# Linear attention and expert-choice FFN on one core: accumulator zeros and the second x1 copy written from the chip during selection, accumulators merged in small steps, gate on the features-major layout

## The chip, the cores and the metric

The kernel runs on one core of a Trainium2 chip. The metric is device microseconds of one execution. Before the change three runs took 751.9, 754.59 and 756.48 us, median 754.59. One execution was profiled.

## The reference

Two layers in a row, over 16 sequences of 512 tokens (T = 8192) with 128 features:

```python
q, k, v = x @ wq_w + wq_b, x @ wk_w + wk_b, x @ wv_w + wv_b       # 16 heads of 8
gate = sigmoid(x @ wg_w + wg_b)
q, k = feature_map(q), feature_map(k)                             # x + 1 if x > 0 else exp(x)
kv = einsum('bnhd,bnhe->bhde', k, v)
z = 1.0 / (einsum('bnhd,bhd->bnh', q, k.sum(axis=1)) + 1e-06)
out = einsum('bnhd,bhde,bnh->bnhe', q, kv, z)
x1 = layernorm(x + gate * out @ out_w + out_b)

scores = softmax(x1 @ gate_w.T).T                                 # 16 experts
w, idx = top_k(scores, 1024)                                      # each expert picks 1024 tokens
eo = ((gelu(x1[idx] @ Wg.T) * (x1[idx] @ Wu.T)) @ Wd.T) * w       # 512 hidden
flat_out = zeros.at[idx].add(eo)
y = layernorm(x1 + flat_out + shared_ffn(x1))                     # shared: 256 hidden
```

## The kernel before, in words

Each engine has one program in order, and semaphores tie them together. SP issues the plain DMAs, GpSimd (POOL) the indirect ones.

**Attention** (`attention(i, par)` on every engine, 16 steps and two more to drain) is pipelined over three sequences: step i projects sequence i, finishes sequence b = i - 1 and normalizes and routes sequence i - 2. `xT` (features on partitions) and `x` (tokens on partitions) are loaded by SP, lines 314 and 316. TensorE goes through its parts in this order: K, V, Q, G (gate), transposes of y(b), transposes of x1(i-2), kv sums, the output product (b), routing logits (i-2), numerator and denominator (i). K and G have their bias added by a matmul with `bpair` (line 1010), for which a high and a low part of both bias rows are made at the start. Q is made with features on partitions, in one 512-column product. VectorE divides (`y1`, line 685), multiplies by the gate (`y`, line 691), normalizes x1 (line 695) and then makes `kf`, `qf`, `kvks` and the residual (line 730). ScalarE takes tanh for the gate (line 532) and copies the transposed y out of PSUM (`yT`, line 536). SP then writes x1 out, twice (lines 325 and 326), and after that issues the load of the next xT. GpSimd adds the output bias to x (line 416), copies x1 to `X1` (line 419) and makes the rstd.

**Tables in HBM.** `rows[0]` and `rows[1]` hold for each token 400 floats: an accumulator (128), x1 (128), the 16 scores, another accumulator (128). The two SP writes of a step carry, beside x1, the zeros with which the accumulators 0, 1 and 2 begin. Accumulator 3 begins as shared FFN plus x1, written from `so` (line 351).

**Selection.** VectorE searches each expert's threshold by counting (line 772), TensorE adds the counts up, and between them all engines but VectorE work on the shared FFN (`shared`). SP writes the scores into both tables (line 345) and stores the shared sums. Buffer `so` is used again two steps later, when its store has landed.

**Experts** (`routed(i, par)`, 16 experts and three more steps). GpSimd gathers 8 parts of 128 tokens for expert e (line 456) into one of three buffers, `xg`: x1, the scores and, for e < 13 (`CHAINED`), the row's own accumulator, so 272 floats; VectorE then adds it to the weighted output (line 927) and GpSimd scatters the sum (line 470) to accumulator e % 4. Experts 13 to 15 multiply only (line 931), and their scatters add in HBM, into accumulator 0 (line 473), each after the one before has landed. GpSimd's order is gather 0, 1, 2, then scatter(e), gather(e + 3). TensorE makes each product in three parts (lines 1180 to 1182). SP loads weights (lines 332, 333), one expert ahead of their use.

**Merging.** Accumulator 1 is loaded to `sums` (8 pieces of 1024 floats a partition, line 358) when expert 9 has landed, accumulators 2 and 3 through two buffers, `more` (line 365), each load waiting for the add before the last. VectorE adds them (line 942) after the loop over hidden chunks of experts 13, 14 and 15: 5, 6 and 3 adds, and 2 at the end.

**End.** When the last scatter has landed, SP loads accumulator 0 into `X1` (line 383), VectorE adds `sums` and takes statistics (lines 971, 975, 980), ScalarE and VectorE normalize, SP stores (line 393).

## Time and profile before

| | |
|---|---|
| median of 3 runs | 754.59 us (751.9 to 756.48) |
| the profiled execution | 748.79 us, span 747.0 us |
| mean granted TensorE clock | 0.909 |
| TensorE matmuls busy | 580.4 us, 78% |
| VectorE busy | 567.0 us, 76% |
| GpSimd busy | 422.7 us, 57% (each indirect DMA with 0.30 us of issue more) |
| ScalarE busy | 366.2 us, 49% |
| DMA | 95.82 MB, mean 128 GB/s |

Busy shares are means over stages with different limits, so the profile is read by stage: attention to about 199 us, selection to 316, the experts with gathers, scatters and merging to 703, the end to 747. In a timeline the first number is the start, the second the time of the group (a group "x8" is eight instructions in a row), and brackets hold the idle time of the engine before it and what ended it. SPq and POOLq are the queues of those engines. A DMA's time to landing is from its issue to its semaphore.

### The profile page before, as it was taken

How to read it: one execution, taken by the hardware profiler on the slowest of the kernel's cores; microseconds unless marked ns; L12 is line 12 of the kernel's file. 1: busy time of each engine (PE TensorE's matmuls, PEld its weight loads, DVE VectorE, ACT ScalarE, POOL GpSimd, SP SyncE). 2: the span in 40 equal slices, each digit the busy share in tenths (PEclk: the TensorE clock that was granted, in tenths of full speed). 3: DMA queues.
4: the chain of work that ended last, by engine and by line, in shares of the span. 5: the costliest groups of instructions: out<-in, count | busy, mean ns of one | idle time of the engine just before them, and what ended most of it. 6: DMA issues, size and time to landing. Idle time of an engine off the chain costs nothing. (4 is left out here: it accounts for less than half of the span.)

```text
span 747.0 us, 10697 instructions
## 1 busy us (share of the span) xinstructions
PE 580.4 (78%) x3064; PEld 451.9 (60%) x3064; DVE 567.0 (76%) x1326; ACT 366.2 (49%) x671; POOL 422.7 (57%) x397
## 2 busy tenths in 40 slices
PE   6898988898487777869999999999898895764000
PEld 4687777786344545457777877777676674553000
DVE  4758677777699998678888888898685785665195
ACT  4455354453533343446666666666463562432055
POOL 2223133222344545576777777777777777745474
PEclk9999999999789999999999999999998997968555
DMA  6345654553661111164333333333329636655575
GB/s 192 101 149 153 200 170 159 171 165 122 220 79 28 29 42 29 37 188 119 123 111 120 110 104 105 113 122 110 114 70 309 191 92 189 113 104 103 105 208 159
DMA packets 113499, 95.82 MB, mean 128 GB/s; under 512 B 23602, under 2 KB 101554, under 8 KB 113460
## 3 DMA queue, kind: packets, MB, share of 16 engines
q1 hardware_dynamic: 100624, 70.62, 32.3%
q0 software_dynamic: 12544, 24.66, 13.4%
q8 instruction: 18, 0.29, 0.2%
q14 instruction: 21, 0.17, 0.1%
q10 hardware_dynamic: 292, 0.07, 0.1%
HBM read 56.01 MB, written 39.32 MB: 128 GB/s over the span
## 5 line engine op out<-in xcount | busy, mean ns | idle before, releaser
L456 POOL DMA_INDIRECT picking<-rows,idx x128 | 133.3, 1042 | 38.9 <-issue 38.9
L1180 PE MATMUL bank<-xgTh,wguh 128*128 128x512 f32 x256 | 106.6, 416 | 31.7 <-DVE wdl L867 21.1
L470 POOL DMA_INDIRECT rows<-work,idx x104 | 111.1, 1068 | 35.5 <-issue 31.4
L590 ACT ACTIVATE work<-bank 128x512 f32<-128x512 f32 x128 | 76.3, 596 | 69.9 <-PE bank L1182 68.2
L883 DVE TENSOR_TENSOR work<-work,bank 128x512 f32<-128x512 f32 x128 | 87.8, 686 | 21.1 <-PE bank L1182 4.7
L1181 PE MATMUL bank<-xgTl,wguh 128*128 128x512 f32 x256 | 103.1, 403 | 0.0
L1182 PE MATMUL bank<-xgTh,wgul 128*128 128x512 f32 x256 | 103.0, 402 | 0.0
L873 DVE TENSOR_TENSOR hTl<-work,hTh 128x512 fp32r<-128x512 f32 x128 | 88.0, 687 | 1.6
L584 ACT ACTIVATE hTh<-work 128x512 fp32r<-128x512 f32 x128 | 80.2, 627 | 14.7 <-DVE work L883 14.7
L1180 PEld LDWEIGHTS bank<-xgTh,wguh 128*128 128x128 f32 x256 | 50.1, 196 | 51.3 <-DVE wdl L867 21.5
L434 POOL TENSOR_TENSOR work<-work 128x512 f32<-128x512 f32 x30 | 41.1, 1373 | 41.0 <-ACT work L564 40.9
L422 POOL TENSOR_SCALAR work<-work 128x4 f32<-128x4 f32 x16 | 3.6, 228 | 102.6 <-DVE work L739 102.6
L1012 PE MATMUL bank<-wkvg_s,work 128*128 128x128 f32 x384 | 57.2, 305 | 0.0
L1182 PEld LDWEIGHTS bank<-xgTh,wgul 128*128 128x128 f32 x256 | 50.0, 195 | 11.4
L772 DVE TENSOR_SCALAR_CACHE_REDUCE picking<-picking,cand 128x1024 f16<-128x1024 uint16 x45 | 55.2, 1276 | 1.8 <-DVE quota L800 0.6
L473 POOL DMA_INDIRECT rows<-work,idx x24 | 42.0, 1752 | 24.6 <-DVE work L931 17.9
L1012 PEld LDWEIGHTS bank<-wkvg_s,work 128*128 128x128 f32 x384 | 50.7, 211 | 8.0 <-issue 8.0
L1181 PEld LDWEIGHTS bank<-xgTl,wguh 128*128 128x128 f32 x256 | 50.3, 197 | 8.3
L1180 PE MATMUL bank<-hTh,wdh 128*128 128x512 f32 x128 | 52.5, 410 | 0.0
L1182 PE MATMUL bank<-hTh,wdl 128*128 128x512 f32 x128 | 51.0, 398 | 0.0
L1181 PE MATMUL bank<-hTl,wdh 128*128 128x512 f32 x128 | 50.8, 397 | 0.0
L608 ACT ACTIVATE work<-bank 128x512 f32<-128x512 f32 x32 | 19.1, 597 | 53.6 <-PE bank L1182 53.6
(177 smaller groups left out, 1240.6 us busy)
## 6 DMA issues: line engine op xcount, KB each, us to landing
rows<-work SPq DMA_DIRECT2D x16, 800.0 KB, 3.7
rows<-work SPq DMA_DIRECT2D x16, 512.0 KB, 5.6
work<-in_wgu SPq DMA_DIRECT2D x16, 512.0 KB
picking<-rows SPq DMA_DIRECT2D x16, 512.0 KB, 4.3
work<-in_xT SPq DMA_DIRECT2D x16, 256.0 KB, 5.5
work<-in_x SPq DMA_DIRECT2D x16, 256.0 KB, 5.3
work<-in_wd SPq DMA_DIRECT2D x16, 256.0 KB
rows<-work SPq DMA_DIRECT2D x16, 256.0 KB, 2.3
```

Of the source, the lines that this page charges most:

```text
L456: pool.indirect_dma_start(out=xg[:, e % NXG, a, 0:width], out_offset=None, in_=rows[e % NACC // 2], in_offset=bass.IndirectOffsetOnAxis(ap ...
L470: pool.indirect_dma_start(out=rows[m // 2], out_offset=where, in_=eo[:, e % 2, a, :], in_offset=None, element_offset=WIN * (m % 2)).then_i ...
L473: pool.indirect_dma_start(out=rows[m // 2], out_offset=where, in_=eo[:, e % 2, a, :], in_offset=None, element_offset=WIN * (m % 2), comput ...
L584: act.activation(hTh[:, k % IC, k // IC * HALF:(k // IC + 1) * HALF], hraw[:, k % 2], ACT.Copy).then_inc(s_hhi, 1)
L590: act.activation(gg[:, k % 2], psGG[k % 2][:, :], ACT.Gelu).then_inc(s_gg, 1)
L772: last = dve.tensor_scalar((junk, gtm, eqm)[m][:, :], bits[:, :], cand[:, m + 1:m + 2], None, ALU.is_ge, ALU.add, accum_out=cnt[:, m:m + 1])
L873: dve.tensor_tensor(hTl[:, k % IC, part], hraw[:, k % 2], hTh[:, k % IC, part].bitcast(F32), ALU.subtract).then_inc(s_hlo, 1)
L883: dve.tensor_tensor(hraw[:, k % 2], gg[:, k % 2], psUU[k % 2][:, :], ALU.mult).then_inc(s_h, 1)
L1012: last = pe.matmul(ps[:, a * D:(a + 1) * D], xTb[:, par, a * P:(a + 1) * P], wkvg_s[:, n * D:(n + 1) * D], start=(bias is None), stop=(bia ...
L1180: pe.matmul(ps, lhs[0], rhs[0], start=first, stop=False)
L1181: pe.matmul(ps, lhs[0], rhs[1], start=False, stop=False)
L1182: return pe.matmul(ps, lhs[1], rhs[0], start=False, stop=last)
```

## The change

Four things are done.

1. In attention SP writes x1 once a step, to `rows[0]` alone (256 KB, pieces of 512 bytes). During the shared FFN of the selection stage it writes, two per step for 16 steps, 32 pieces of 512 KB: zeros from a tile of 128 floats read again and again, for accumulators 0, 1 and 2, and x1 from `X1` for `rows[1]`. The first gather waits for those of `rows[0]`, gather(3) and ScalarE's first expert step for those of `rows[1]`.
2. Experts 0 to 2 no longer gather their accumulator (144 floats instead of 272) and only multiply.
3. Accumulator 2 is merged by eight adds, one after the chunks k = 2, 4, 6 of experts 13 and 14 and k = 2, 5 of 15. Accumulator 3 is loaded to eight places that have become free (`late`) and added by eight adds behind the last expert's output. The weights of expert 13 are loaded after two of the eight loads of accumulator 1, those of 14 after all, those of 15 after two loads of accumulator 2.
4. The gate is made with features on partitions, by one 512-column product without a bias matmul; the bias goes into the tanh. y1 is transposed without the gate, and VectorE's multiply by the gate reads the transposed y1 in PSUM and writes `yT`; ScalarE's copy and the multiply ahead of the transposes are gone. On VectorE the new multiply stands behind `kf` and ahead of `qf`.

```diff
-ROW = WIN + D
 NXG = 3
 NACC = 4
 CHAINED = 13
-ADDS = {13: (0, 5), 14: (5, 11), 15: (11, 14)}
+NSTAGE = 2
+ADDS = {13: {2: 0, 4: 1, 6: 2}, 14: {2: 3, 4: 4, 6: 5}, 15: {2: 6, 5: 7}}
...
+        def carries(e):
+
+            return NACC - 1 <= e < CHAINED
+
+        def window(e):
+
+            at = ACC_AT[acc_of(e) % 2]
+            return (min(at, XAT), max(at + D, SAT + E)) if carries(e) else (XAT, SAT + E)
...
+        late = []
+        for at, n in ((picking(ST * WIN), 2), (work(), 4), (picking(2 * ST * WIN), 2)):
+            late += [at([P, FT, D]) for _ in range(n)]
...
-                    sp.dma_start(rows_tok[0][:, bass.ds((i - 2) * TPB, TPB), :], x1row[:, par]).then_inc(s_row[par], 16)
-                    sp.dma_start(rows_tok[1][:, bass.ds((i - 2) * TPB, TPB), 0:2 * D], x1row[:, par, :, 0:2 * D]).then_inc(s_row[par], 16)
+                    sp.dma_start(rows_tok[0][:, bass.ds((i - 2) * TPB, TPB), XAT:SAT], x1[:, par]).then_inc(s_row[par], 16)
...
+                if live(i):
+                    n, tiles = i // 8, slice(i % 8 * FT, i % 8 * FT + FT)
+                    none = zeros[:, :].unsqueeze(1).broadcast_to([P, FT, D])
+                    sp.dma_start(acc_tok[2 * n][:, tiles, :], none).then_inc(s_filled[n], 16)
+                    if n:
+                        sp.dma_start(rows_tok[1][:, tiles, XAT:SAT], X1[:, tiles, :]).then_inc(s_filled[n], 16)
+                    else:
+                        sp.dma_start(acc_tok[1][:, tiles, :], none).then_inc(s_filled[n], 16)
...
-            def more_load(n):
-                if n % NG == 0:
-                    sp.wait_ge(*scattered(10 + n // NG))
-                wait(sp, s_added, n - 1)
-                g = n % NG
-                sp.dma_start(more[:, n % 2], acc_tok[2 + n // NG][:, g * FT:(g + 1) * FT, :]).then_inc(s_more[n % 2], 16)
+            def more_load(g):
+                if g == 0:
+                    sp.wait_ge(*scattered(10))
+                wait(sp, s_added, g - NSTAGE + 1)
+                sp.dma_start(more[:, g % NSTAGE], acc_tok[2][:, g * FT:(g + 1) * FT, :]).then_inc(s_more[g % NSTAGE], 16)
+
+            def late_load(g):
+                if g == 0:
+                    sp.wait_ge(*scattered(11))
+                    sp.wait_ge(s_eo, 2 * 13 + 2)
+                if g == 2:
+                    sp.wait_ge(s_wlo, 3 * E)
+                if g == 6:
+                    sp.wait_ge(s_eo, 2 * 14 + 2)
+                sp.dma_start(late[g], acc_tok[3][:, g * FT:(g + 1) * FT, :]).then_inc(s_late, 16)
...
             weights(12, 0)
-            for g in range(NG):
+            for g in range(2):
                 sum_load(g)
             weights(13, 1)
-            for n in range(2):
-                more_load(n)
+            for g in range(2, NG):
+                sum_load(g)
             weights(14, 0)
+            for g in range(NSTAGE):
+                more_load(g)
             weights(15, 1)
-            for n in range(2, 2 * NG):
-                more_load(n)
+            for g in range(NSTAGE, 5):
+                more_load(g)
+            for g in range(2):
+                late_load(g)
+            for g in range(5, NG):
+                more_load(g)
+            for g in range(2, NG):
+                late_load(g)
             sp.wait_ge(*scattered(E - 1))
...
+                    pool.wait_ge(s_score_rows[1], 16 * 8)
+                    pool.wait_ge(s_filled[1], 16 * 2 * NG)
...
-                    wait(act, s_y, i - 1)
-                    act.activation(gate[:, par], psG[:, :].rearrange("p (t d) -> p t d", d=D), ACT.Tanh, scale=0.5).then_inc(s_gate, 1)
-                if live(b):
-                    wait(act, s_ytps, b + 1)
-                    wait(act, s_ops, b - 1)
-                    act.activation(yT[:, q], psYT, ACT.Copy).then_inc(s_yT, 1)
...
-                    wait(dve, s_y1, b + 1)
-                    wait(dve, s_gate, b + 1)
-                    wait(dve, s_ytps, b - 1)
-                    dve.scalar_tensor_tensor(y[:, q], gate[:, q], 1.0, y1[:, q], ALU.add, ALU.mult).then_inc(s_y, 1)
...
+                if live(b):
+                    wait(dve, s_gate, b + 1)
+                    wait(dve, s_ytps, b + 1)
+                    wait(dve, s_ops, b - 1)
+                    dve.scalar_tensor_tensor(yT[:, q], gateT_b[:, q], 1.0, psYT, ALU.add, ALU.mult).then_inc(s_yT, 1)
...
+                        if k in ADDS.get(b, {}):
+                            add_more(ADDS[b][k])
...
-                        if b < CHAINED:
-                            first = 0 if left else XSC
+                        if carries(b):
...
+            def add_late(g):
+                if g == 0:
+                    dve.wait_ge(s_late, 16 * NG)
+                dve.wait_ge(s_added, g + 1)
+                dve.tensor_tensor(sums[g], sums[g], late[g], ALU.add).then_inc(s_added, 1)
...
-            for n in range(14, 2 * NG):
-                add_more(n)
+            for g in range(NG):
+                add_late(g)
...
-                    project(psG, i, par, 2, 1).then_inc(s_gps, 1)
+                    pe.matmul(psG[:, :], wkvg_s[:, 2 * D:3 * D], xTb[:, par], start=True, stop=True).then_inc(s_gps, 1)
```

## Rows read from the trace of the kernel before

**Rows 1.** Windows view by stage: length; PE, PEld, DVE, ACT, POOL busy; PE clock; DMA.

```profile
36.65:169.99 133.34, 121.20 (x817) 100.31 (x817) 97.03 (x289) 64.29 (x120) 37.73 (x48) 0.96 0.55 168
...
199.83:315.90 116.07, 91.10 (x403) 56.08 (x402) 101.87 (x208) 44.85 (x75) 59.23 (x44) 0.95 0.23 50
...
350.65:634.76 284.11, 256.42 (x1248) 206.11 (x1247) 232.32 (x444) 167.54 (x304) 220.72 (x208) 0.96 0.45 131
634.76:702.91 68.15, 34.21 (x148) 26.92 (x146) 36.31 (x48) 19.45 (x35) 42.05 (x24) 0.78 0.54 94
...
350.00:500.00 150.00, 144.86 (x728) 116.85 (x727) 133.54 (x262) 99.09 (x180) 116.13 (x110) 1.00 0.37 113
```

**Rows 2.** Waits view, 30 to 180 us, TensorE.

```profile
PE bank L1010 <- DMA work<-in_xT: 14.2, 8, 2.1
```

**Rows 3.** Timeline of the DMA queue, one step: start us, us.

```profile
118.67 0.40 SPq L325 DMA_DIRECT2D rows<-work  x1
...
119.82 0.99 SPq L314 DMA_DIRECT2D work<-in_xT  x1
```

**Rows 4.** Timeline of GpSimd, the last experts: idle before in brackets.

```profile
633.52 0.94 POOL L456 DMA_INDIRECT picking<-rows,idx  x1 [0.30 <-issue]
...
649.42 2.37 POOL L473 DMA_INDIRECT rows<-work,idx  x1 [0.30 <-issue]
...
684.71 2.39 POOL L473 DMA_INDIRECT rows<-work,idx  x1 [7.42 <-DVE work L931]
...
699.56 1.55 POOL L473 DMA_INDIRECT rows<-work,idx  x1 [0.30 <-issue]
```

**Rows 5.** Merging adds: one line, L942 (the merging adds), all: durations ns, waits.

```profile
L942 DVE TENSOR_TENSOR work<-work,picking x10: 1217/1224/1226, 614.1 to 677.7; 128x1024 f32<-128x1024 f32 x10
...
  DMA picking<-rows: 18.6, 9
```

**Rows 6.** Timeline of VectorE, the same step.

```profile
115.60 0.28 DVE L685 TENSOR_TENSOR work<-wide,work 128x128 f32<-128x128 f32 x1
116.01 1.45 DVE L691 SCALAR_TENSOR_TENSOR work<-work 128x512 f32<-128x512 f32 x1
117.39 1.10 DVE L695 TENSOR_SCALAR work<-work 128x128 f32<-128x128 f32 x4
```

**Rows 7.** Timeline of GpSimd, the same step.

```profile
115.64 1.27 POOL L416 TENSOR_TENSOR work<-work,bo_s 128x512 f32<-128x512 f32 x1
```

**Rows 8.** Page, part 6: an issue's KB and us to landing.

```profile
rows<-work SPq DMA_DIRECT2D x16, 256.0 KB, 2.3
```

**Rows 9.** One line, L314 (the loads of xT).

```profile
DMA to landing us min/median/max: 2.6/5.5/5.9
```

**Rows 10.** Timeline of TensorE, a step at full clock.

```profile
104.03 0.50 PE L1010 MATMUL bank<-bpair,onespair 33*128 33x512 f32 x1 [2.05 <-DMA work<-in_xT]
...
106.34 1.02 PE L1025 MATMUL bank<-work,wq_s 128*128 128x512 f32 x2
107.30 0.50 PE L1010 MATMUL bank<-bpair,onespair 33*128 33x512 f32 x1
...
108.72 0.49 PE L1034 MATMUL wide<-cst,work 128*128 128x128 f32 x3
```

**Rows 11.** Timeline of TensorE, a step with a slow stretch.

```profile
125.43 0.50 PE L1010 MATMUL bank<-bpair,onespair 33*128 33x512 f32 x1 [2.00 <-DMA work<-in_xT]
...
130.36 0.49 PE L1010 MATMUL bank<-bpair,onespair 33*128 33x512 f32 x1
```

**Rows 12.** Timeline of TensorE between 292 and 295 us: 512-column products in pairs.

```profile
292.98 1.02 PE L1089 MATMUL bank<-X1T,wsgu_s 128*128 128x512 f32 x2
293.84 1.02 PE L1092 MATMUL bank<-X1T,wsgu_s 128*128 128x512 f32 x2
```

**Rows 13.** Timeline of VectorE after the last step of attention.

```profile
186.07 1.09 DVE L655 TENSOR_TENSOR picking<-picking 128x896 f32<-128x896 f32 x1
```

**Rows 14.** Page, part 2: GB/s of 40 slices of 18.7 us.

```profile
GB/s 192 101 149 153 200 170 159 171 165 122 220 79 28 29 42 29 37 188 119 123 111 120 110 104 105 113 122 110 114 70 309 191 92 189 113 104 103 105 208 159
```

More of the change, by code:

```diff
@@ L34 @@
 XSC = D + E
+XAT = D
+SAT = XAT + D
+ACC_AT = (0, SAT + E)
+ROW = 2 * D + XSC
 WIN = D + XSC
-ROW = WIN + D
 NXG = 3
@@ L176, in program @@
         x1Ts = at([P, 2, SEQ])
-        nk, kf, gate = (at([P, 2, TPB, D]) for _ in range(3))
+        nk, kf = (at([P, 2, TPB, D]) for _ in range(2))
+        gateT_b = at([P, 2, SEQ])
         v1 = at([P, 2, TPB, D + 1])
@@ L203, in program @@
         xg = at([P, NXG, ST, WIN])
-        more = at([P, 2, FT, D])
         cnt, ge = sb("cnt", [P, 3]), sb("ge", [P, 3])
@@ L278, in program @@
         s_row = [sem(f"s_row{n}") for n in range(2)]
-        s_soft, s_exp, s_score_rows = sem("s_soft"), sem("s_exp"), sem("s_score_rows")
+        s_soft, s_exp, s_score_rows = sem("s_soft"), sem("s_exp"), [sem(f"s_score_rows{n}") for n in range(2)]
         s_sgps, s_sups, s_sops = sem("s_sgps"), sem("s_sups"), sem("s_sops")
@@ L290, in program @@
         s_sums, s_added = sem("s_sums"), sem("s_added")
-        s_more = [sem(f"s_more{n}") for n in range(2)]
+        s_more = [sem(f"s_more{n}") for n in range(NSTAGE)]
+        s_filled, s_late = [sem(f"s_filled{n}") for n in range(2)], sem("s_late")
         s_trps, s_xhi, s_xlo, s_whi, s_wlo, s_eoT, s_backps = (
@@ L351, in shared @@
                     sp.dma_start(acc_tok[NACC - 1][:, bass.ds(b * TPB, TPB), :], so[:, q]).then_inc(s_accst[q], 16)
-            sweep(sp, shared, 1)
+            for i in range(NB + 1):
+                shared(i, i % 2)
             def sum_load(g):
@@ L404, in _ @@
                 pool.memset(times[:, n:n + 1], float(n)).then_inc(s_pool0, 1)
[L405 to L407 removed]
+            pool.memset(zeros[:, :], 0.0).then_inc(s_pool0, 1)
             pool.wait_ge(s_pool0, NPOOL0)
@@ L452, in gather @@
                 pool.wait_ge(s_idx, e + 1)
-                left = e < CHAINED and e % 2 == 0
-                width = WIN if e < CHAINED else XSC
+                first, last = window(e)
                 for a in range(ST):
-                    pool.indirect_dma_start(out=xg[:, e % NXG, a, 0:width], out_offset=None, in_=rows[e % NACC // 2],
+                    pool.indirect_dma_start(out=xg[:, e % NXG, a, 0:last - first], out_offset=None, in_=rows[acc_of(e) // 2 if carries(e) else 0],
                                             in_offset=bass.IndirectOffsetOnAxis(ap=idx[:, e, a:a + 1], axis=0),
-                                            element_offset=0 if left else D
-                                            ).then_inc(s_gath[e % NXG][a // HT], 16)
+                                            element_offset=first).then_inc(s_gath[e % NXG][a // HT], 16)
             def scatter(e):
@@ L499, in _ @@
             for row in (0, 32):
-                act.dma_start(brow_s[row:row + 1, 0:2 * TPB * D], brow).then_inc(s_wbias, 16)
+                act.dma_start(brow_s[row:row + 1, 0:TPB * D], brow).then_inc(s_wbias, 16)
             act.dma_start(bcol[:, :], bcols).then_inc(s_wproj, 16)
@@ L505, in _ @@
             act.wait_ge(s_pool0, NPOOL0)
-            for n in range(2):
-                for row in (0, 32):
-                    act.activation(bpair[row:row + 1, n, :], brow_s[row:row + 1, n * TPB * D:(n + 1) * TPB * D], ACT.Copy).then_inc(s_bhi, 1)
-            act.wait_ge(s_qb, 2)
+            for row in (0, 32):
+                act.activation(bpair[row:row + 1, :], brow_s[row:row + 1, 0:TPB * D], ACT.Copy).then_inc(s_bhi, 1)
+            act.wait_ge(s_qb, 3)
             def attention(i, par):
@@ L889, in routed @@
                     low(2 * IC - 1)
-                for n in range(*ADDS.get(b, (0, 0))):
-                    add_more(n)
                 if live(i):
@@ L916, in routed @@
                 if live(b):
-                    left = b < CHAINED and b % 2 == 0
-                    col = (2 * D if left else D) + b
+                    col = SAT - window(b)[0] + b
+                    first = ACC_AT[acc_of(b) % 2] - window(b)[0]
                     own = xg[:, b % NXG]
@@ L1030, in attention @@
                 if live(b):
-                    wait(pe, s_y, b + 1)
+                    wait(pe, s_y1, b + 1)
                     wait(pe, s_yT, b)
                     for a in range(TPB):
-                        last = pe.transpose(psYT[:, a * P:(a + 1) * P], y[:, q, a, :], ident)
+                        last = pe.transpose(psYT[:, a * P:(a + 1) * P], y1[:, q, a, :], ident)
                     last.then_inc(s_ytps, 1)
@@ L1222, in routed @@
                         pe.wait_ge(s_gath[c % NXG][h], 16 * HT * (c // NXG + 1))
-                        first = D if c < CHAINED and c % 2 == 0 else 0
+                        first = XAT - window(c)[0]
                         wait(pe, s_gg, (c - 1) * 2 * IC + 2 * IC - 1 + h)
```

97 lines of the change are left out of this document (49 added, 48 removed).

## The prediction

> **What bounds the kernel now.** I read the windows by stage first, then the waits, then the timelines where a wait ends last. A difference of 0.5% (3.8 us) is about what a measurement of this kernel can tell from none.
>
> In the attention stage 12 steps of the loop take 133.3 us, 11.1 each, and TensorE is busy 121.2 of them [rows 1]. So TensorE's program sets the pace. But it stands still 14.2 us in 8 steps before the first matmul of a step (L1010), until the load of xT has landed [rows 2]. That load stands in SP's queue behind the two row writes, which wait for x1: rows at 118.67, xT at 119.82 [rows 3]. In the selection stage VectorE is busy 101.9 of 116.1 us, and DMA is at 0.23 [rows 1].
>
> In the experts' stage up to 634.8 us GpSimd is busy 220.7 of 284.1 us with 208 indirect DMAs, each followed by 0.30 us of issue: 220.7 + 208 x 0.30 = 283.1, so it never waits [rows 1, 4]. GpSimd is the bound there, although TensorE is busy 90%: what VectorE or TensorE lose before 634.8 is lost anyway. After it, 68.2 us pass until the last scatter has landed, with GpSimd busy only 42.1 [rows 1]. It waits for expert 15's output (7.42 us before 684.71 [rows 4]), and likewise for expert 14's. These are late because VectorE makes its merging adds in blocks and stands 18.6 us in 9 of them until the next load has landed [rows 5].
>
> **Attention: xT.** Two writes (1312 KB) become one of 256 KB, and the zero columns leave. The gate multiply L691 (1.45 us in this step) also leaves VectorE ahead of L695 [rows 6]. But GpSimd's L416 runs 115.64 to 116.91 [rows 7], and L691 evidently waited for it; L695 now meets it instead. From y1's end at 115.9 it is held to 116.9 and ends at 118.0 instead of 118.5. Rows go out at 118.2 and xT at about 118.9, one issue (0.5 us) fewer between, in place of 119.82. A 256 KB write of just such 512-byte pieces lands in 2.3 us [rows 8]; xT took 2.6 us at the least, 5.5 at the median [rows 9]. I take 3.3 (2.3 for the write, the rest of its own queue behind it): landed at 122.2. A step without waits is (133.3 - 14.2 - 3 x 1.7)/12 = 9.5 us; this step began 9.5 + 2.0 before 125.43, at 113.9 [rows 1, 2, 11], so the load is due at 123. The wait goes: -14.2. Were it still 5.5, it would land at 124.4 and most of the wait would stay. Ends: 0 and -14.2; I take the whole, as the queue ahead is what shrank.
>
> **Attention: the gate.** K's start to gate's start is 107.30 - 104.03 = 3.27 us in one step, 130.36 - 125.43 = 4.93 in another [rows 10, 11]. The second has stretched matmuls (the granted clock of the stage is 0.96 on average [rows 1]: mostly the upper of its two levels, 2.4 GHz, and at 1.2 GHz in such stretches), 1.66 us lost. There are 4 such steps, each behind an xT wait. While TensorE is busy 144.9 of 150 us, the clock is 1.00 [rows 1], so I let these 4 go with the waits: -6.6 (ends 0 and -6.6). The gate itself: from Q's start to the first transpose 2.38 us [rows 10]. It becomes one 512-column product like Q, and such pairs follow at 0.86 us [rows 12]: about 0.95 + 0.86 + 0.1 = 1.9. Sixteen steps by 0.47: -7.5. The bias matmul, its brow half and the memsets stand before the first step; within 0.5 us, taken as 0.
>
> **Attention: yT.** ScalarE's copy goes and VectorE's multiply now writes yT from PSUM; it has the shape of the 0.7 us operations in this loop, so VectorE keeps its load (97.0 of 133.3 busy [rows 1]). It sits behind the transposes, and qf is queued behind it; qf, kvh and kvks are wanted only by the last product, two products later, so in the loop this costs 0. After the loop it stands behind the reductions L653 and L655 (1.09 each [rows 13]) on VectorE, where ScalarE was free: +0.6 (0 to 2.2). VectorE is late next, by a margin of a few tenths in a step of 9.1 us.
>
> **Selection.** Thirty-two writes of 512 KB are added from SP, two ahead of each store of so, whose wait for s_acc stays as it was. The stage has 116 us [rows 1], 7.3 per pair of writes. Where eight loads of this size stand together the DMA engines moved 309 GB/s [rows 14], so a pair takes 3.4 us. What waits for the stores (so's reuse two steps later) has that room: 0. gather(0) wants only the first half, gather(3) the second, long issued by then. If this cover is gone, every step grows (rival D).
>
> **Experts to 634.8.** Three gathers become narrower, 24 of 208 and with the same number of descriptors: 0. The first scatter starts 0.4 us sooner (one multiply per half in place of four): -0.4. The small adds move into the loops of experts 13 and 14, where GpSimd is the bound. One scatter beside an add took 2.39 us, one alone 1.55 [rows 4], so 0.84 for each add: six now stand before GpSimd's gather(15), against five of which some cost less: +2.0 (0 to +5). On SP the weights of 13 pass six sum loads, which brings them earlier; GpSimd hides that. The first late loads wait for expert 13's output and merging loads 5 to 7 stand behind them, wanted from the end of expert 14's loop on; one such wait cost 18.6/9 = 2.1 us before [rows 5], and there is room, so 0.
>
> Here a rule of the Trainium skill would speak otherwise (SBUF — State Buffer, on which ops grab the shared pair): a tensor_tensor with both inputs in SBUF takes only the read interface, and descriptor generation needs the write interface, so it should not be delayed. The rows above show a delay. By the rule the sum would be about 5 us lower.
>
> **The tail.** Scatter 13 starts at 634.8 (633.52 + 0.94 + 0.30); its last part starts at 649.42 and lands 3.4 later, 652.8: 18.1 us as before. Expert 14's output has no adds in blocks before it and is there. Scatter 14: eight parts at 1.55 + 0.30 [rows 4], 13.0 to the last, and 3.4 to land: 16.4. The eight late adds of 1.22 us [rows 5] fall here, some 3.3 parts beside them at 0.84 to 0.9: +3.0 (0 by no delay, +9.8 if they shut GpSimd out). Scatter 15: 16.4. Sum 53.9 against 68.2 [rows 1]: -14.2. An expert takes 284.1/13 = 21.9 us at GpSimd's pace [rows 1] and no more on TensorE, so with gather(15) landed near 637, expert 15's output is there by 659, while its scatter starts at 672; so GpSimd's own scatters and their landings are late next. The 44 us after that stay; its adds of sums find late adds done.
>
> **Sum**: -14.2 - 6.6 - 7.5 + 0.6 - 0.4 + 2.0 - 14.2 = -40.3 us. The profiled execution took 748.8 us (span 747.0 and 1.8 around it), so 708.5 by it; the median of the three runs is 754.6, 5.8 above, and against it I say 714.3, rounded to 714.
>
> **Rivals.**
>
> A. The attention step finds another wait: xT still lands late, or VectorE's chain, now with yT in the middle, takes its place. For it: the margin is under 1 us. Against: the queue is a fifth. Of attention only the gate's part stays: -7.5 + 0.6 - 0.4 + 2.0 - 14.2 = -19.5, 735.
>
> B. The tail does not shorten: late adds shut GpSimd out, or the late loads hold up the merging adds as before. For it: the 0.84 us per add. Against: the adds of 9.8 us fit in less than the 14.2 gained. -40.3 + 14.2 = -26.1, 728.
>
> C. The adds cost GpSimd nothing: -3.0 and -2.0 more, 709. Against it: 2.39 beside 1.55. The skill's rule above is this case.
>
> D. Slower. The 32 writes fill the queue; the stores of so come late, ScalarE waits for so's buffer, TensorE's counts stand behind it and VectorE's search waits for them. It decides from 40.3/16 = 2.5 us more per step of 7.3, that is when a pair takes 9.8 us instead of the 3.4 above. At the 5.5 us median of queued loads one after the other, with the store's 2.3, a step takes 13.3: +96, 810. Against: 309 GB/s.
>
> E. The change does not do what it says: waits go, and times stay within 0.5%, 754. TensorE at 91% in attention makes that unlikely.
>
> **How the numbers follow.** Forecast 0.59, A 0.17, B 0.13, C 0.05, D 0.04, E 0.02. The likeliest is 714. The range: low end 714 - 5 (C) - 5.8 (should the new median lie like the profile) = about 703, high end to A's 735. Between them lie the forecast, B and C, and about half of A, some 0.85 with part of the unknown costs outside. Faster by over 0.5%: 0.59 + 0.17 + 0.13 + 0.05 = 0.94; same 0.02; slower 0.04.
>
> **What would show it.** L1010's wait for in_xT near 0, 12 steps of the loop near 110 us, xT landing in about 3.3 us, granted clock 0.99 or more there: right. xT's wait replaced by one of yT or qf: A. SP's stores of so waited for by ScalarE, selection over 120 us: D. From GpSimd's last gather to the last scatter's landing 54 us, with no wait of GpSimd for L931 but for landings only; scatters beside late adds 2.4 us: right. A tail of 60 or more, or L942's waits still above 5 us, makes the tail's term wrong.

## The result, and the profile after

The changed kernel takes 701.35 us (median of 4 runs, 697.66 to 705.4) against 753.73 us (4 runs): ratio 0.9303, 95% interval 0.9227 to 0.938. That is faster by 52 us, where 40 were forecast, and 1.65 us below the low end of the range. The profiled execution took 697.66 us, span 695.9, against 748.8 and 747.0.

First the windows view of the kernel after (columns as in [rows 1]). K(i) is TensorE's first matmul of step i. Lines: 12 steps of attention, K(3) to K(15); from there to the scores' first transpose; selection to gather 0; to the first scatter; to the end of gather 15; to the last scatter's landing; the rest.

```profile
32.30:140.50 108.20, 107.34 (x734) 88.67 (x733) 95.87 (x285) 58.33 (x108) 37.45 (x48) 1.00 0.32 87
140.50:167.80 27.30, 18.37 (x107) 14.20 (x107) 22.00 (x81) 11.24 (x20) 8.14 (x10) 0.85 0.13 35
167.80:284.00 116.20, 92.41 (x406) 55.97 (x407) 101.73 (x208) 45.77 (x77) 59.04 (x44) 0.95 0.74 186
284.00:318.20 34.20, 28.72 (x169) 23.51 (x168) 26.16 (x47) 18.13 (x34) 23.53 (x24) 0.90 0.54 145
318.20:598.38 280.18, 260.97 (x1289) 208.76 (x1288) 238.11 (x442) 175.94 (x318) 216.76 (x208) 0.99 0.44 138
598.38:652.11 53.73, 23.07 (x109) 17.76 (x107) 27.35 (x35) 12.69 (x23) 39.74 (x24) 0.77 0.56 99
652.11:695.90 43.79, 0.00 (x0) 0.00 (x0) 30.78 (x155) 21.16 (x53) 22.85 (x16) 0.50 0.68 192
```

The second to fourth stretch of the kernel before, cut at the same events (the selection row of [rows 1] begins 1 us later):

```profile
169.99:198.87 28.88, 20.70 (x113) 16.11 (x113) 20.14 (x71) 12.27 (x22) 6.96 (x8) 0.81 0.42 144
198.87:315.90 117.03, 92.06 (x406) 57.04 (x407) 101.87 (x208) 45.81 (x77) 59.23 (x44) 0.94 0.23 52
315.90:350.65 34.75, 28.82 (x171) 23.68 (x170) 26.60 (x51) 18.56 (x35) 23.66 (x24) 0.95 0.59 162
```

Twelve steps fell from 133.34 to 108.20 us [rows 1]; TensorE is busy 107.34 of them, so it no longer waits, and its granted clock there is 1.00. The selection carries the new writes (DMA share 0.74 instead of 0.23) and is not longer. The experts' stage fell from 284.11 to 280.18 us, the tail from 68.15 to 53.73 us.

TensorE's longest waits between 30 and 180 us, from the waits view (total us, times, longest). None is for xT, which cost 14.2 us before [rows 2]:

```profile
PE bank L1084 <- DVE work L731: 4.0, 1, 4.0
PE wide L1154 <- DVE S L708: 2.8, 1, 2.8
```

The queue of one step, from the timeline of SP, and what became of xT's landing (one line's view, L333) and of the row write (page, part 6). They answer to [rows 3, 9, 8]:

```profile
90.90 0.40 SPq L344 DMA_DIRECT2D rows<-work  x1
91.84 0.34 SPq L333 DMA_DIRECT2D work<-in_xT  x1
...
DMA to landing us min/median/max: 2.5/2.9/5.0
...
rows<-work SPq DMA_DIRECT2D x32, 256.0 KB, 2.4
```

One write stands ahead of xT, and xT lands in 2.9 us at the median instead of 5.5. (The page's group of 32 writes holds the 16 row writes and the 16 stores of `so`, both of 256 KB.)

The end, from GpSimd's timeline (idle before in brackets). It answers to [rows 4]:

```profile
622.95 1.55 POOL L516 DMA_INDIRECT rows<-work,idx  x1 [0.30 <-issue]
624.81 2.14 POOL L516 DMA_INDIRECT rows<-work,idx  x1 [0.30 <-issue]
627.26 1.97 POOL L516 DMA_INDIRECT rows<-work,idx  x1 [0.30 <-issue]
629.53 1.97 POOL L516 DMA_INDIRECT rows<-work,idx  x1 [0.30 <-issue]
631.80 1.97 POOL L516 DMA_INDIRECT rows<-work,idx  x1 [0.30 <-issue]
635.77 1.55 POOL L516 DMA_INDIRECT rows<-work,idx  x1 [2.00 <-DMA rows<-work,idx]
```

GpSimd waits only for landings (3.81 and 2.00 us), no longer for expert 15's output. Four scatters are longer than 1.55 us. Beside them VectorE makes its eight late adds back to back (timeline of VectorE; "x3, 3.49" is three adds, 1.13 apart):

```profile
624.32 2.35 DVE L986 TENSOR_TENSOR work<-work,picking 128x1024 f32<-128x1024 f32 x2
626.59 3.49 DVE L986 TENSOR_TENSOR work<-work 128x1024 f32<-128x1024 f32 x3
629.99 1.22 DVE L986 TENSOR_TENSOR S<-S,work 128x1024 f32<-128x1024 f32 x1
631.13 2.35 DVE L986 TENSOR_TENSOR sums_more<-sums_more,picking 128x1024 f32<-128x1024 f32 x2
```

**A reading that the experiments test.** I set all 208 transfers of GpSimd in the stage beside VectorE's operations. Alone, a gather takes 0.94 us and a plain scatter 0.97. Those of 1.2 us or more (24 before, 16 after) each start while VectorE is inside an operation with two SBUF inputs: after, always a low part of the weights (L906, L909); before, 18 times one of those, four times an add of 1024 columns and twice the low part of h. They are longer by what is left of that operation, less about 0.12 us. One such meeting, from the timelines of GpSimd and VectorE:

```profile
376.37 1.46 POOL L500 DMA_INDIRECT picking<-rows,idx  x1 [0.30 <-issue]
...
376.33 0.69 DVE L906 TENSOR_TENSOR wgul<-work,wguh 128x512 fp32r<-128x512 f32 x1
```

Shorter holds are more frequent: of the 208 transfers 78 begin inside the low part of h (L915), most of them about 0.4 us into it, and these take 1.12 us. A transfer that had begun earlier is not stretched. Two gathers that began together with an add (within 0.01 us) took 0.95 us. Operations with an input in PSUM (L925, L972) cost nothing. Of the six adds placed before gather 15 none lengthened a transfer in this profile. The reading is: GpSimd is held at the start of a transfer, and as it never rests in this stage, each hold is time. It is the "Theory 1" of the expectations on GpSimd; in the others "Theory 1" stands for what each of them says.

### The profile page after: what moved, and what is told of

The parts are those of the page before. It is cut to its first block, busy times and chain, and to the rows that moved or that the text cites. A ratio compares the mean times of both kernels' runs of the same rounds, so it can differ in the third digit from the quotient of the medians.

```text
span 695.9 us, 10370 instructions
## 1 busy us (share of the span) xinstructions
PE 555.7 (80%) x2952; PEld 428.7 (62%) x2952; DVE 560.4 (81%) x1308; ACT 358.0 (51%) x653; POOL 413.9 (59%) x394
## 3 DMA queue, kind: packets, MB, share of 16 engines
q0 software_dynamic: 12160, 23.09, 12.7%
## 4 chain that ended last, share of the span: by engine, by line
POOL 37%; PE 26%; DVE 17%; issue 14%; DMA 3%; ACT 2%; ACTq 0%; DVEq 0%; POOLq 0%
POOL picking L500 16%; POOL rows L513 16%; DVE picking L814 6%; POOL rows L516 5%; PE bank L1056 5%; PE bank L1098 2%; PE wide L1104 2%; PE bank L1113 2%; DVE work L1019 2%; PE bank L1069 2%; DMA rows<-work,idx 2%; PE bank L1071 2%; PE wide L1092 2%; DVE X L1015 1%; PE bank L1084 1%
## 5 line engine op out<-in xcount | busy, mean ns | idle before, releaser
L500 POOL DMA_INDIRECT picking<-rows,idx x128 | 131.3, 1026 | 38.9 <-issue 38.9
L513 POOL DMA_INDIRECT rows<-work,idx x104 | 109.0, 1048 | 35.1 <-issue 31.4
L1224 PE MATMUL bank<-xgTh,wguh 128*128 128x512 f32 x256 | 104.1, 407 | 9.0 <-DVE work L925 9.0
L1226 PE MATMUL bank<-xgTh,wgul 128*128 128x512 f32 x256 | 100.8, 394 | 0.0
L1225 PE MATMUL bank<-xgTl,wguh 128*128 128x512 f32 x256 | 100.5, 393 | 0.0
L925 DVE TENSOR_TENSOR work<-work,bank 128x512 f32<-128x512 f32 x128 | 87.7, 685 | 14.1 <-PE bank L1226 1.5
L915 DVE TENSOR_TENSOR hTl<-work,hTh 128x512 fp32r<-128x512 f32 x128 | 87.8, 686 | 1.5
L1224 PEld LDWEIGHTS bank<-xgTh,wguh 128*128 128x128 f32 x256 | 48.6, 190 | 28.5 <-ACT work L628 14.5
L1226 PEld LDWEIGHTS bank<-xgTh,wgul 128*128 128x128 f32 x256 | 48.4, 189 | 11.0
L1225 PEld LDWEIGHTS bank<-xgTl,wguh 128*128 128x128 f32 x256 | 48.6, 190 | 7.7
L954 DVE TENSOR_TENSOR xgTl<-bank,xgTh 128x512 fp32r<-128x512 f32 x32 | 22.0, 689 | 34.1 <-ACT xgTh L650 34.1
L516 POOL DMA_INDIRECT rows<-work,idx x24 | 39.7, 1656 | 12.5 <-issue 6.7
L662 ACT ACTIVATE X<-X,work (+1 forms) x53 | 21.2, 480 | 47.1 <-DVE work L1031 47.1
```

Of the source, the lines that this page charges most:

```text
L500: pool.indirect_dma_start(out=xg[:, e % NXG, a, 0:last - first], out_offset=None, in_=rows[acc_of(e) // 2 if carries(e) else 0], in_offset ...
L513: pool.indirect_dma_start(out=table, out_offset=where, in_=eo[:, e % 2, a, :], in_offset=None, element_offset=at).then_inc(s_scat[acc_of(e ...
L516: pool.indirect_dma_start(out=table, out_offset=where, in_=eo[:, e % 2, a, :], in_offset=None, element_offset=at, compute_op=ALU.add).then ...
L915: dve.tensor_tensor(hTl[:, k % IC, part], hraw[:, k % 2], hTh[:, k % IC, part].bitcast(F32), ALU.subtract).then_inc(s_hlo, 1)
L925: dve.tensor_tensor(hraw[:, k % 2], gg[:, k % 2], psUU[k % 2][:, :], ALU.mult).then_inc(s_h, 1)
L1224: pe.matmul(ps, lhs[0], rhs[0], start=first, stop=False)
```

## The experiments

Each is compared with the kernel before on its own chip. The changed kernel, run three times in all, gave 701.35, 701.34 and 702.05 us; the profiled spans of these were 695.9, 698.0 and 701.5, and their selections 116.2, 117.2 and 119.2 us at granted clocks of 0.95, 0.94 and 0.90. Differences of a few us between profiles are therefore read stage by stage. Two of these three stood beside other experiments as their yardstick.

> The changed kernel once more, unedited, on the chip of the next three, so that their differences from it have their own yardstick. Expected: 0.926 to 0.935 of the kernel before, and again four scatters of 1.97 us or more beside the late adds.

> The changed kernel unedited beside these three, as their yardstick: 0.926 to 0.937 of the kernel before.

Ratios 0.9332 (0.9286 to 0.9379) and 0.9341 (0.9308 to 0.9374). Of the scatters beside the late adds three took 1.96 to 1.97 us each time, not four as expected; the first began within 0.03 us of the first add's start and took 1.55.

### The row writes and the gate

```diff
 # the gate alone, in the kernel before
-project(psG, i, par, 2, 1).then_inc(s_gps, 1)
+pe.matmul(psG[:, :], wkvg_s[:, 2 * D:3 * D], xTb[:, par], start=True, stop=True).then_inc(s_gps, 1)
...
-act.activation(yT[:, q], psYT, ACT.Copy).then_inc(s_yT, 1)
+dve.scalar_tensor_tensor(yT[:, q], gateT_b[:, q], 1.0, psYT, ALU.add, ALU.mult).then_inc(s_yT, 1)
```

> The kernel before with the gate's part alone (features-major gate, one matmul, no bias product, the final product read from PSUM). Theory 1 (the row writes made xT late; the gate only shortens TensorE's step): TensorE waits for xT in about as many steps as before and the wait grows by what the gate saves, so the 12 steps from K(3) to K(15) take 126 to 133 us against 133.3, and the time is 746 to 754 us. Rival (the gate itself is what turned the stage): the 12 steps come under 120 us and the time under 740 us.

Measured: 746.85 us against 750.11, ratio 0.9928 (0.9889 to 0.9967). The 12 steps take 133.29 us, to 0.05 us what they took before. Windows, and the wait for xT:

```profile
35.52:168.81 133.29, 121.68 (x733) 100.22 (x733) 95.81 (x287) 59.21 (x108) 37.50 (x48) 0.88 0.54 168
...
PE bank L1009 <- DMA work<-in_xT: 12.8, 7, 2.0
```

TensorE has the program of the changed kernel (x733) and is busy 14.3 us longer with it, at a granted clock of 0.88. So with the large writes a shorter TensorE program is worth nothing in these steps. The steps and the time are as Theory 1 said, but its wait is not: it did not grow (12.8 us against 14.2). What the gate saved went into the lower clock, 0.88 against 0.96 before. That the loop from x1 over the writes to xT sets the pace fits this, and is argued, not shown.

The reverse puts the old gate into the changed kernel (the same lines the other way round).

> The changed kernel with the old gate. Theory 1: the 12 steps take 9.61 each as the full-clock steps before did, 115.4 us against 108.2, no wait for xT over 0.5 us a step, and the time is 708 to 710 us against 701.4. Rival (xT's wait comes back without the gate, or the gate is worth nothing): over 720, or under 704.

Measured: 713.51 us, ratio 0.9503 (0.9442 to 0.9565). The 12 steps:

```profile
35.43:151.29 115.86, 115.84 (x817) 97.09 (x816) 96.86 (x284) 63.96 (x120) 37.41 (x48) 1.00 0.28 82
```

That is 9.65 a step, TensorE always busy, no wait for xT. So the new rows alone give 133.34 - 115.86 = 17.5 us, and the gate on top of them 115.86 - 108.20 = 7.7 us, 0.64 a step. The whole is 4 us over the expectation; this profile's selection was 120.9 us, with granted clock 0.92.

```diff
 # in the changed kernel: x1 once more, or four times more, each to a table of its own
+for more_rows in spare:
+    sp.dma_start(more_rows[:, bass.ds((i - 2) * TPB, TPB), XAT:SAT], x1[:, par]).then_inc(s_row[par], 16)
```

> The changed kernel with x1 written twice in every attention step, the second time to a table that nothing reads: 512 KB a step instead of 256 (1343 KB before). Theory 1 (xT is late where the writes ahead of it fill the DMA engines for longer than a step leaves): xT lands 0.5 to 2 us later, the 12 steps stay at 108 to 110 us, the time at 701 to 704. Rival (any write ahead of xT costs its landing): 12 steps over 115, the time over 708.

Measured: 702.74 us, ratio 0.9365 (0.9305 to 0.9424), 12 steps 108.5 us. One more write costs nothing that can be told.

> The changed kernel with x1 written five times a step, 1310 KB against 1343 KB before, in five transfers instead of two. Theory 1 (it is the volume): TensorE waits for xT again, the 12 steps take 118 to 133 us, the granted clock of the stage falls under 0.97, and the time is 712 to 727 us. Rival (it was the long rows or the two large issues, not the volume): 12 steps at 108 to 112, under 706 us.

Measured: 732.64 us, ratio 0.9762 (0.9701 to 0.9824). Windows and wait:

```profile
36.30:163.70 127.40, 112.37 (x732) 92.47 (x732) 91.64 (x286) 58.66 (x108) 37.37 (x48) 0.96 0.60 173
...
PE bank L1057 <- DMA work<-in_xT: 17.1, 7, 2.8
```

With about the volume of before, in pieces of 512 bytes and without zero columns, xT's wait is back, longer than before, and most of the 25 us with it. But this edit also adds four issues ahead of xT, and they are the larger part. One step of its queue, and the landing of xT:

```profile
103.19 0.40 SPq L345 DMA_DIRECT2D rows<-work  x1
103.68 2.75 SPq L347 DMA_DIRECT2D spare<-work  x4
106.96 0.37 SPq L334 DMA_DIRECT2D work<-in_xT  x1
...
DMA to landing us min/median/max: 2.7/3.7/5.4
```

From the first write's issue to xT's issue a step here has a median of 3.6 us (changed kernel 0.7, kernel before 1.2), and xT then lands 3.7 us later (2.9 and 5.5 at the median). So of the delay against the changed kernel 2.9 us are issues and 0.8 the landing, while before it was 0.5 and 2.6. The run shows that xT's lateness costs the time. It does not show that volume alone made xT land in 5.5 us: the expectation's rival (the long rows, or two large issues) stays open for that. The time is 5.6 us above my upper end: the selection took 122.0 us at a granted clock of 0.89. Why the clock stays lower there in some kernels was not tested.

### The fills in the selection (rival D)

```diff
 # in the changed kernel: four writes of 512 KB a step instead of two
+for more_rows in spare:
+    sp.dma_start(more_rows[:, tiles, n * D:(n + 1) * D], none).then_inc(s_filled[n], 16)
```

> The changed kernel with four 512 KB writes a step of the selection instead of two (the other two to tables that nothing reads). Theory 1 (the fills are hidden because two a step land within the step, DMA share 0.5 to 0.6 from step 5 on): four don't, SyncE's queue falls behind, the first gather or the first scatter comes 10 to 40 us later, time 711 to 741. Rival (the selection is VectorE's and never waits for a write): selection 116 to 122 us and under 706.

Measured: 730.35 us, ratio 0.9698 (0.9659 to 0.9738). The selection, the stretch to the first scatter, and ScalarE's longest wait (waits view, 168 to 298 us):

```profile
168.20:298.15 129.95, 98.61 (x424) 61.81 (x425) 97.69 (x209) 41.45 (x79) 55.51 (x44) 0.92 1.00 264
...
298.00:348.80 50.80, 30.65 (x152) 25.63 (x151) 25.83 (x47) 17.18 (x33) 23.87 (x24) 0.71 0.63 178
...
ACT work L614 <- DMA rows<-work: 72.6, 12, 7.2
```

The DMA engines are at share 1.00 and ScalarE waits for the stores of so, the very wait that rival D named. With the change's own two writes the share is 0.74, so the "0" for them was right, by a margin of less than a factor of two. This run shows one thing more, on the merging. A gather that began 0.03 us into an add placed between chunks took 2.00 us, and so did (2.01) a scatter 0.05 us into another:

```profile
601.08 2.00 POOL L503 DMA_INDIRECT picking<-rows,idx  x1 [0.30 <-issue]
...
601.05 1.22 DVE L983 TENSOR_TENSOR work<-work 128x1024 f32<-128x1024 f32 x1
```

### The merging

> The kernel before with the merging's part alone. Theory 1 (the parts don't depend on each other): the tail falls from 68.4 to 53 to 55 us, the time by 12 to 18 us, ratio 0.976 to 0.984. Rival (part of the shorter end belongs to the shorter rows or the larger work area of the full change): the ratio is over 0.987.

Measured: 732.39 us against 749.95, ratio 0.9777 (0.9716 to 0.9837). Stage and tail:

```profile
351.04:632.67 281.63, 261.82 (x1285) 209.95 (x1284) 239.82 (x456) 175.02 (x317) 218.53 (x208) 0.99 0.47 136
632.67:686.70 54.03, 23.35 (x110) 17.93 (x108) 27.60 (x36) 12.98 (x23) 40.71 (x25) 0.75 0.58 99
```

> The changed kernel with the old merging: 14 of 16 adds in bunches of five, six and three behind the products of experts 13, 14 and 15, accumulator 3 through the same two buffers, two adds behind the end. Theory 1 (the merging is what shortened the end, and it gave up nothing before): from gather 0 to the last scatter's landing it takes 380 to 387 us (before 387.0, after 368.1), the tail behind gather 15 is 64 to 69 us, and the time is 713 to 720 us against 701.4. Rival (the blind sum: adds beside gathers cost 2.0 us in the stage and the end gains 14.2): 711.5 to 713.5 us, with the stage from the first scatter to gather 15 at 278 us. Rival 2 (the end is shorter for another reason): under 704.

Measured: 715.94 us, ratio 0.9554 (0.9491 to 0.9618). Windows, and two scatters of GpSimd's timeline:

```profile
320.11:605.48 285.37, 256.83 (x1257) 206.29 (x1256) 231.90 (x433) 169.15 (x308) 222.28 (x208) 0.97 0.43 131
605.48:670.60 65.12, 31.84 (x141) 25.14 (x139) 34.81 (x45) 18.24 (x33) 42.97 (x24) 0.79 0.55 98
...
630.79 1.55 POOL L499 DMA_INDIRECT rows<-work,idx  x1 [8.18 <-DVE work L955]
...
652.48 2.52 POOL L499 DMA_INDIRECT rows<-work,idx  x1 [5.49 <-DVE work L955]
```

Alone the merging takes 14.1 us off the tail and 2.5 off the stage; taken out of the changed kernel it gives back 11.4 and 5.2. With the blocks back GpSimd waits 8.18 and 5.49 us for an expert's output (L955), as before. Both ways it comes to 16.6 us in these two stretches: the merging's gain does not depend on the other parts, and it is a gain in the stage too. The blind sum had a loss there.

### What holds GpSimd

```diff
 # the late adds take their second operand from PSUM; accumulator 3 is left out of the sums
-dve.tensor_tensor(sums[g], sums[g], late[g], ALU.add).then_inc(s_added, 1)
+for h in range(2):
+    part = sums[g].rearrange("p t d -> p (t d)")[:, h * 512:h * 512 + 512]
+    last = dve.tensor_tensor(part, part, psX[h][:, :], ALU.add)
```

> The changed kernel whose eight late adds take their second operand from PSUM, in halves of 512 columns; the late accumulator's sums are left out. Theory 1 (a scatter on GpSimd is held at its start only while a VectorE operation with two SBUF inputs runs): the four scatters beside them take 1.55 us each instead of 2.14, 1.97, 1.97, 1.97, the tail is 1.9 us shorter, and the time 699 to 700 us. Rival (any VectorE work beside them costs the same): 1.9 to 2.1 us each, time unchanged. Rival 2 (the Trainium skill, SBUF - State Buffer: tensor_tensor does not lock the descriptor generator out): no lengthening belongs to these adds, so none goes away.

Measured: 701.8 us, ratio 0.9358 (0.9299 to 0.9418), which the time can't tell from the changed kernel. The trace can. Its adds ran from 630.7 to 640.3 us, and beside them:

```profile
630.73 1.55 POOL L516 DMA_INDIRECT rows<-work,idx  x1 [0.30 <-issue]
632.59 1.55 POOL L516 DMA_INDIRECT rows<-work,idx  x1 [0.30 <-issue]
634.45 1.55 POOL L516 DMA_INDIRECT rows<-work,idx  x1 [0.30 <-issue]
636.31 1.55 POOL L516 DMA_INDIRECT rows<-work,idx  x1 [0.31 <-issue]
```

No hold is left, and from gather 15 to the last scatter it takes 48.4 us against 50.7, 49.7 and 51.0. This agrees with Theory 1; but these adds were also of 512 columns, and a run below has 1.55 us beside adds of 512 columns from SBUF too. So this run does not tell the operand's place from the size.

> The changed kernel with the eight late adds made twice over (the sums are then not the reference's). Theory 1: the second eight run from 633.4 to 642.6 us beside four more scatters of the last chunk, each of which takes 1.97 instead of 1.55 us, so the last landing comes 1.7 us later and the time is 703 us. Rival (the blind sum's 0.84 us per add): 6.7 us later, 708. Rival 2 (nothing is held): no change.

Measured: 706.13 us, ratio 0.94 (0.9336 to 0.9464). The edit repeats the loop of late adds, so every late sum is added twice. Three more scatters took 2.46, 1.97 and 1.97 us; gather 15 to the last scatter took 52.5 us, 1.5 to 2.8 more than in the changed kernel. Eight more adds cost some 2 us, not the 6.7 of "0.84 per add". The median lies 4.8 us above the changed kernel's, which did not run beside it; against the run with PSUM adds, on the same chip, it is 4.3 us, and the stretch from gather 15 to the last scatter is 4.1 us longer.

```diff
 # small operations: late adds in four, low parts of the weights in two (of 256 columns)
+for t in range(0, FT, 2):
+    last = dve.tensor_tensor(sums[g][:, t:t + 2], sums[g][:, t:t + 2], late[g][:, t:t + 2], ALU.add)
...
+for u in range(0, 512, 256):
+    s = slice(u, u + 256)
+    last = dve.tensor_tensor(wgul[:, par, n, s], wgu_s[:, par, n, s], wguh[:, par, n, s].bitcast(F32), ALU.subtract)
```

> The changed kernel with each late add made as four of 256 columns. Theory 1 (held to the end of the running operation): the scatters beside them take 1.55 to 1.9 us instead of 1.97, the tail is about 1.2 us shorter, the rest unchanged: some 700 us, which the clock can't tell from 701. Rival (bytes count, not where the operation ends): 1.97 each or more, no gain.

> The changed kernel with VectorE's operations on two SBUF inputs made smaller where GpSimd starts beside them: each late add as four of 256 columns, each low part of the weights as two of 256. Theory 1 (a GpSimd transfer that starts inside such an operation is held to its end, so a shorter one holds it less): the stage from the first scatter to gather 15 falls by 2 to 3 us, the tail by 1.2, the time by 3 to 4.5 us against the changed kernel, though VectorE has more to do (some 5 us). Rival (the delay goes with the bytes moved, or VectorE's extra work lands on the path): no gain, or 1 to 5 us slower.

Measured: the quarters alone 708.35 us, ratio 0.9415 (0.9362 to 0.9468), 7 us slower than the changed kernel beside them; both 703.5, ratio 0.9334 (0.9288 to 0.9379). Both theories missed what came. GpSimd and VectorE with the quarters alone:

```profile
630.32 1.70 POOL L516 DMA_INDIRECT rows<-work,idx  x1 [0.31 <-issue]
632.33 8.41 POOL L516 DMA_INDIRECT rows<-work,idx  x1 [0.30 <-issue]
...
631.19 4.10 DVE L987 TENSOR_TENSOR work<-work 128x256 f32<-128x256 f32 x12
635.21 1.42 DVE L987 TENSOR_TENSOR S<-S,work 128x256 f32<-128x256 f32 x4
636.55 2.75 DVE L987 TENSOR_TENSOR sums_more<-sums_more,picking 128x256 f32<-128x256 f32 x8
```

One scatter took 8.41 us and ended 1.4 us after the train of small adds. In the run with both edits one took 9.76. So the hold does not end with the operation in which it began, if the next one follows at once and is short. In the stage, though, where such halves stand in twos, the transfers of 1.2 us or more fell from 17 to 4, and first scatter to gather 15 took 273.8 us against 279.6.

> The changed kernel with the low parts of the weights made in halves of 256 columns, the late adds as in the changed kernel (1024 columns). Theory 1 (the stage is GpSimd's, and what VectorE's operations hold of it is time; the halves free 5.7 us of it, the train of small late adds was what took it back): from the first scatter to gather 15 it takes 273 to 275 us against 279.6, the tail as in the changed kernel, the time 5 to 6.5 us less, 695 to 697. Rival (the gain of the stage is lost to a later landing, or belongs to the phase of one run): 700 to 703.

Measured: 695.75 us, ratio 0.9262 (0.9221 to 0.9303), against 702.05 for the changed kernel beside it. The stage here, and in the changed kernel beside it:

```profile
322.59:597.02 274.43, 260.64 (x1287) 207.40 (x1286) 240.04 (x482) 175.31 (x318) 211.30 (x208) 0.99 0.45 141
```

```profile
322.43:603.42 280.99, 261.78 (x1282) 209.58 (x1281) 236.43 (x440) 175.19 (x317) 217.90 (x208) 0.98 0.44 137
```

The stage is 6.56 us shorter and GpSimd's busy time 6.60 us less, while VectorE works 3.6 us more. That is what Theory 1 says, in one pair of rows, and this version beats both kernels.

> The same, and the low part of each h (512 columns, 8 an expert) in halves too. Theory 1: the 67 GpSimd transfers that start 0.38 us into such an operation and take 1.12 instead of 0.96 us are held less, another 3 to 8 us off the stage, 688 to 694 us. Rival (VectorE's extra work, some 0.07 us each for 128, holds TensorE back, or GpSimd is held to the end of the second half as it was to the end of the whole): the stage stays within 2 us of the run with the weights' halves alone, or is up to 5 us longer.

Measured: 709.38 us, ratio 0.9443 (0.9411 to 0.9474). The stage:

```profile
322.55:609.43 286.88, 265.66 (x1293) 207.06 (x1291) 249.07 (x595) 176.76 (x320) 223.77 (x208) 0.99 0.44 135
```

GpSimd is busy 12.5 us more than with the weights' halves alone. The rival came: transfers are held to the end of the second half. But most of these begin inside it. The ones that began some 0.4 us into the whole operation, with 0.30 us left of it, took 1.12 us; now many begin 0.05 to 0.10 us into the second half, with 0.33 us left, and take 1.19. And more of the 208 meet a low part of h at all, 95 against 67; what these take above a transfer alone sums to 17.7 us against 8.0, most of the 12.5. So these are still held to the end of the operation in which they begin; five that met the first half of a weight's low part were held through the second as well. Why more of them meet one was not tested.

> The changed kernel with each late add in two of 512 columns. With four of 256 one scatter took 8.4 us, beside whole adds 1.97. Theory 1 (short operations back to back leave GpSimd no opening): a scatter held for over 3 us here too, 702 to 708 us. Rival (an operation of 512 columns is long enough to let it in at its end, and it is held less than beside 1024): 1.55 to 1.9 us each, 699 to 701.

Measured: 700.57 us, ratio 0.9343 (0.9295 to 0.9391), as the rival said. No scatter beside the 512-column adds was longer than 1.55 us; gather 15 to the last scatter took 48.5 us.

> The weights' low parts in halves of 256 columns and the late adds in halves of 512, the two edits that each took holds off GpSimd's transfers. Theory 1 (they don't depend on each other): stage 273 to 275 us, the four scatters beside the late adds 1.55 us each, tail 1.5 to 2 us shorter, 692 to 695 us, ratio to the kernel before 0.920 to 0.926. Rival (whether a transfer is held hangs on the phase in which the train of adds meets it, so the halves' gain does not carry over once the stage ends elsewhere): one or more scatters of 1.9 us or longer, 695 to 698.

Measured: 695.75 us, ratio 0.9257 (0.9213 to 0.93), stage 275.2 us, gather 15 to the last scatter 48.4 us, four scatters beside the late adds 1.55 and a fifth 1.61. The trace has both gains, in another phase of the adds to the scatters as well. The time is 0.75 us over Theory 1's upper end and does not tell this version from the one with the weights' halves alone.

## Why the prediction was right or wrong

The profile's gain is 747.0 - 695.9 = 51.1 us; the sum had 40.3. In order:

- **Attention, xT and slow stretches (-14.2 - 6.6).** Right. Both went with the large row writes: the rows alone give 17.5 of the 12 steps' 25.1 us. xT lands in 2.9 us (taken: 3.3). One of the eight waits stood before K(3), so the 9.5 us of a step without waits took one wait too many out of the 12 steps; without the old writes such a step has 9.65.
- **The gate (-7.5).** The step was mis-sized a little (0.64 us a step instead of 0.47, from the run without it), and it was presented as a term of its own, which it is not: with the old writes it is worth 0 in the 12 steps. To K(15) both together gave 29.5 us where the sum has 27.9.
- **yT at the end of attention (+0.6).** Wrong in sign. That stretch fell from 28.9 to 27.3 us, in every kernel with the new rows, the old gate included; in the three with the old rows it was 28.9, 28.9 and 30.2. So it is not the gate's. What in the rows' part does it was not separated; it is not the volume of the row writes, as with five of them it is 27.3 too.
- **Selection (0).** Right: 117.0 to 116.2 us in the profiles; 117.2 and 119.2 in the changed kernel's other two, at granted clocks of 0.94 and 0.90. Rival D's mechanism exists, shown with doubled writes.
- **First scatter (-0.4).** Measured -0.6.
- **The adds beside GpSimd (+2.0).** This is the step that failed: measured -3.9. It priced each add at 0.84 us, from the one scatter of 2.39 [rows 4]; but that was one meeting of a scatter's start with an add, and an add that no transfer starts in costs nothing. GpSimd's busy time fell by 4.0 us, as much as the stage. What its 208 transfers took above 0.94 us (gather) or 0.97 us (scatter) sums to 21.8 us before and 17.8 after: beside the adds 2.6 and 0.0, beside the low parts of the weights 7.8 and 7.1, beside those of h 10.5 and 9.8, the rest 0.9 and 0.9. So the blocks had lengthened four transfers and the six small adds none, and 1.4 us lie in which other starts fall into an operation of VectorE; why those moved is open. That the small adds lengthened none is in part luck: with doubled fills they lengthened two, by 1.0 us each. Putting the blocks back made the stage 5.2 us longer. Nothing in the range's parts had allowed for a gain here. With the stage as long as before, the time would be some 705 us (701.35 + 3.9, an estimate), inside the range. The three narrower gathers, counted there as 24 of the 208, stand before the first scatter and are none of them; the 0 for them is not touched by that.
- **The tail (-14.2).** Right: -14.4, 53.7 us against 53.9. Its term for the late adds was +3.0 and the four held scatters show +1.9 (1.97 to 2.14 us each, not the 2.4 of its sign). Scatter 13 to the start of scatter 14 took 19.0 us instead of 18.1, so that two misses of 1 us cancel.
- **Profile and median.** The new median lies 3.7 us above the profile's run, not 5.8; this is 2.1 us of the miss of 12.7. The rest is in the terms above, 5.9 of it in the stage and 2.2 in yT's stretch.

Rival C, which named the Trainium skill's rule (SBUF — State Buffer, on which ops grab the shared pair), would have given 709, with the adds free. The holds are real, though: 1.97 beside 1.55 us, and none with an operand in PSUM. The same page of the Trainium skill also says, under "Who interferes with whom": "A DVE instruction with two SBUF inputs contends with a GpSimd instruction that reads SBUF". An indirect transfer is given its row indices in SBUF, so that sentence fits what the traces show, that only the start of a transfer is held. That it is this reading which is held is argued, not shown.

## What to carry to other kernels

Where an engine never rests, list its own instructions by duration and ask what each long one met at its start. One meeting is not a price per operation. A part that only shortens an engine which waits for something else has no term of its own; cost it after the wait is gone. Cutting the operations beside such an engine smaller helped for the weights (in twos; in the trace for the late adds too) and hurt for h (in twos) and for the late adds in fours: try the size, and look at the trace.

## What the runs showed of the hardware that I had not expected

- In these traces an indirect DMA of GpSimd is held only where it starts inside a VectorE operation with two SBUF inputs (a gather 1.46 us instead of 0.94, a scatter with add 1.97 instead of 1.55); an operation with an input in PSUM (L925, 0.69 us) beside it leaves it at 0.94 to 1.00 us. Begun, it is not stretched. Begun together with an add of 1024 columns, two gathers took 0.95.
- A train of 32 adds of 256 columns, 0.34 us apart, shut one scatter out for 8.4 and 9.8 us instead of 1.55. Adds of 1024 columns cost most scatters that met them 0.40 to 1.05 us (what was left of the add, less 0.13), adds of 512 none, or 0.06 in one case. Why short ones leave no opening is open.
- The same 512-column subtraction cut in two freed 6.6 us of GpSimd's busy time for the weights (three an expert) and cost 12.5 us for h (eight an expert). The stage's length follows GpSimd's busy time in both.
- TensorE's granted clock over the same instructions was 0.88 with the large row writes and 1.00 without: 121.68 against 107.34 us busy, where in the first it had stood still before seven steps.
